# Two key projections computed together from chunked transfers at the start of a cross-attention and FFN kernel

### What is the reference?

```python
def xattn(hidden, ctx, mask, bias, ln_weight, w_q, w_k, w_v, w_out):   # 32 heads of 128
    xn = rmsnorm(hidden) * ln_weight
    h_q, h_k, h_v = heads(xn @ w_q.T), heads(ctx @ w_k.T), heads(ctx @ w_v.T)   # weights 4096 x 512
    score = einsum('bqhd,bkhd->bhqk', h_q, h_k) + bias
    score = where(mask, softmax(where(mask, score, -inf)), 0.0)
    return hidden + einsum('bhqk,bkhd->bqhd', score, h_v).reshape(b, lq, 4096) @ w_out.T

def ffn(x, Wg, Wu, Wd, ag, au, ad):                                    # 512 -> 1376 -> 512
    return ((silu((x @ Wg.T) * ag) * ((x @ Wu.T) * au)) @ Wd.T) * ad

x = x + xattn(layernorm(x), ctx, mask, ...)
x = x + ffn(layernorm(x), ...)
```

### Which lines change?

k0 and k1 are laid out in four chunks of the contraction, each holding the rows of both items (512 KB). Four transfers bring them: the first with ctx (256 KB) in front, the third with x, the per-row factors and the mask in front. Both items, ctx and x now lie in one tile, `first`, whose places serve later as the buffers 0 and 1. TensorE multiplies chunk by chunk, k0's and then k1's products of each, into two banks; the four filler products between k0 and k1 are gone. The next loads into buffers 0 and 1 both wait for the end of the pair. The two fill tables are other ones.

```diff
-SECOND_PRODUCTS = 4
...
-FIRST_LOADS = 2
+PAIR = 2
...
+PAIR_WIDTH = PAIR * D
+CTX_AT = 0
+PAIR_AT = [DC * S, DC * S + PAIR_WIDTH, DC * S + 2 * PAIR_WIDTH + XW, DC * S + 3 * PAIR_WIDTH + XW]
+X_AT = DC * S + 2 * PAIR_WIDTH
+FIRST = DC * S + XW + DC * PAIR_WIDTH
+BEGIN = [range(CTX_AT, PAIR_AT[1]), range(PAIR_AT[1], X_AT), range(X_AT, PAIR_AT[3]), range(PAIR_AT[3], FIRST)]
+WITH_CTX, WITH_X = 0, 2
...
-HI_FILL = [0, 0, 0, 2, 2, 0, 3, 0, 1, 0, 2, 2, 0, 1, 1, 1, 1, 0, 2, 0, 2, 2, 2, 0, 0, 2, 0, 2, 2, 2, 0, 1, 1, 0, 2,
-           2, 0, 2, 0, 0, 3, 0, 1, 3, 0, 2, 1, 0, 2, 0, 2, 1, 1, 2, 2, 4, 4, 2, 2, 4, 0, 0]
-LO_FILL = [0, 0, 0, 2, 2, 4, 2, 2, 0, 4, 2, 4, 2, 2, 4, 0, 1, 3, 5, 1, 2, 2, 2, 5, 1, 2, 1, 1, 1, 2, 3, 2, 1, 2, 2,
-           1, 2, 3, 0, 1]
...
+HI_FILL = [0, 0, 0, 1, 3, 1, 1, 2, 0, 0, 2, 2, 0, 0, 2, 0, 2, 1, 1, 0, 2, 2, 1, 0, 1, 2, 1, 3, 0, 2, 0, 0, 4, 0, 0,
+           0, 1, 1, 2, 1, 3, 0, 0, 3, 0, 0, 3, 0, 2, 0, 2, 0, 4, 0, 2, 4, 4, 0, 4, 0, 4, 0]
+LO_FILL = [0, 0, 0, 2, 2, 2, 4, 2, 0, 4, 2, 5, 1, 2, 4, 0, 1, 3, 4, 0, 4, 3, 1, 4, 2, 2, 1, 1, 1, 2, 3, 1, 3, 2, 0,
+           2, 1, 1, 3, 1]
...
-        raw = [sb(f"raw{i}", [P, DC * D]) for i in range(RAW)]
+        first = sb("first", [P, FIRST])
+        raw = [first[:, PAIR_AT[c]:PAIR_AT[c] + DC * D] for c in range(0, DC, DC // PAIR)]
+        raw += [sb(f"raw{i}", [P, DC * D]) for i in range(PAIR, RAW)]
...
-        ctx_raw = sb("ctx_raw", [P, DC, S])
-        x_row = sb("x_row", [P, XW])
+        ctx_raw = first[:, CTX_AT:DC * S].rearrange("p (c n) -> p c n", n=S)
+        x_row = first[:, X_AT:X_AT + XW]
...
-        begin_in = [sem(f"begin_in{n}") for n in range(FIRST_LOADS)]
+        begin_in = [sem(f"begin_in{n}") for n in range(DC)]
         w_in = [sem(f"w_in{i}") for i in range(RAW)]
-        x_in, ctx_in, ag_in, ad_in = (sem(n) for n in ("x_in", "ctx_in", "ag_in", "ad_in"))
+        ag_in, ad_in = (sem(n) for n in ("ag_in", "ad_in"))
...
-            return 16 * len(range(i, 0, -RAW)) + (16 if i == len(ITEMS) - 1 else 0)
+            return 16 * len(range(i, PAIR - 1, -RAW)) + (16 if i == len(ITEMS) - 1 else 0)
...
-                return wo[n] if kind == "o" else {"q": wq, "k": wk, "v": wv}[kind][n - (kind == "k")]
+                return wo[n] if kind == "o" else {"q": wq, "k": wk, "v": wv}[kind][n - PAIR * (kind == "k")]
...
                 if i >= RAW:
-                    before = ITEMS[i - RAW]
+                    before = ITEMS[max(i - RAW, PAIR - 1)]
                     if before in WHOLE:
                         sp.wait_ge(item_done, done(before))
                     else:
                         sp.wait_ge(lo_ready, made_by(before, len(pieces(before)) - 1))
-                if i == 0:
-                    width = DC * D // FIRST_LOADS
-                    for part in range(FIRST_LOADS):
-                        sp.dma_start(raw[0][:, part * width:(part + 1) * width], w_begin[part]).then_inc(begin_in[part], 16)
-                    return
...
-            sp.dma_start(ctx_raw[:, :, :], ctxt).then_inc(ctx_in, 16)
-            load(0)
-            sp.dma_start(x_row[:, :], x).then_inc(x_in, 16)
-            for i in range(1, len(ITEMS)):
+            for part, source_of in enumerate([begin, pairs[0], begin_x, pairs[1]]):
+                cols = BEGIN[part]
+                sp.dma_start(first[:, cols.start:cols.stop], source_of).then_inc(begin_in[part], 16)
+            for i in range(PAIR, len(ITEMS)):
...
-            act.wait_ge(ctx_in, 16)
+            act.wait_ge(begin_in[WITH_CTX], 16)
...
-            dve.wait_ge(x_in, 16)
+            dve.wait_ge(begin_in[WITH_X], 16)
...
+                if item in ITEMS[0:PAIR]:
+                    if item == ITEMS[0]:
+                        first_pair()
+                    return
...
-                    pe.wait_ge(ctx_in, 16)
+                    pe.wait_ge(begin_in[WITH_CTX], 16)
...
+            def first_pair():
+
+                for c in range(DC):
+                    pe.wait_ge(begin_in[c], 16)
+                    for n in range(PAIR):
+                        dst = TURNED_BANK[ITEMS[n]]
+                        for h in range(HG):
+                            start = PAIR_AT[c] + n * D + h * DH
+                            mm = pe.matmul(dst[:, h * S:(h + 1) * S], first[:, start:start + DH], ctx_raw[:, c, :],
+                                           start=c == 0 and h == 0, stop=c == DC - 1 and h == HG - 1, skip_group_check=True)
+                        if c == DC - 1:
+                            mm.then_inc(item_done, 1)
+
             def turned_products(item):
 
-                kind, g = item
                 dst = TURNED_BANK[item]
-                if kind == "q":
-                    pe.wait_ge(x_whole, 1)
-                else:
-                    pe.wait_ge(ctx_in, 16)
+                pe.wait_ge(x_whole, 1)
                 for c in range(DC):
-                    moving = x_turned_whole[:, c * S:(c + 1) * S] if kind == "q" else ctx_raw[:, c, :]
-                    if item == ITEMS[0]:
-                        if c % (DC // FIRST_LOADS) == 0:
-                            pe.wait_ge(begin_in[c * FIRST_LOADS // DC], 16)
-                    elif c == 0:
+                    if c == 0:
                         pe.wait_ge(w_in[INDEX[item] % RAW], loaded(INDEX[item]))
                     for h in range(HG):
-                        mm = pe.matmul(dst[:, h * S:(h + 1) * S], chunk_of(raw, item, c, range(h * DH, (h + 1) * DH)), moving,
+                        mm = pe.matmul(dst[:, h * S:(h + 1) * S], chunk_of(raw, item, c, range(h * DH, (h + 1) * DH)),
+                                       x_turned_whole[:, c * S:(c + 1) * S],
                                        start=c == 0 and h == 0, stop=c == DC - 1 and h == HG - 1, skip_group_check=True)
                 mm.then_inc(item_done, 1)
...
-                if (kind, n) == ITEMS[1]:
-                    keep_running(SECOND_PRODUCTS)
...
+    first_k = a("L0_xattn_w_k")[0:PAIR * GW].reshape(PAIR, GW, DC, P).transpose(2, 3, 0, 1).reshape(DC, P, PAIR_WIDTH)
...
-        "w_begin": a("L0_xattn_w_k")[0:GW].reshape(GW, FIRST_LOADS, DC // FIRST_LOADS, P).transpose(1, 3, 2, 0)
-                                          .reshape(FIRST_LOADS, P, DC // FIRST_LOADS * GW),
+        "pairs": first_k[1::2],
...
-        "in_x": np.concatenate([x[b], per_row, np.ascontiguousarray(mask[b]).view(np.float32)], axis=1),
-        "in_ctxt": np.ascontiguousarray(ctxt[b].reshape(S, DC, P).transpose(2, 1, 0)),
+        "in_begin": np.concatenate([ctxt[b].reshape(S, DC, P).transpose(2, 1, 0).reshape(P, DC * S), first_k[WITH_CTX]], axis=1),
+        "in_begin_x": np.concatenate([x[b], per_row, np.ascontiguousarray(mask[b]).view(np.float32), first_k[WITH_X]], axis=1),
```

More of the change, by code:

```diff
@@ L92, in rows_of @@
     return LAST_ROWS if item[0] == "d" and FB[item[1]][0] + chunk == FC - 1 else P
-def loads(item):
-    return FIRST_LOADS if item == ITEMS[0] else 1
 def pieces(item):
@@ L113, in made_by, with program @@
     return QUEUE.index((item, piece)) + 1
-HI_FILL = [0, 0, 0, 2, 2, 0, 3, 0, 1, 0, 2, 2, 0, 1, 1, 1, 1, 0, 2, 0, 2, 2, 2, 0, 0, 2, 0, 2, 2, 2, 0, 1, 1, 0, 2,
-           2, 0, 2, 0, 0, 3, 0, 1, 3, 0, 2, 1, 0, 2, 0, 2, 1, 1, 2, 2, 4, 4, 2, 2, 4, 0, 0]
-LO_FILL = [0, 0, 0, 2, 2, 4, 2, 2, 0, 4, 2, 4, 2, 2, 4, 0, 1, 3, 5, 1, 2, 2, 2, 5, 1, 2, 1, 1, 1, 2, 3, 2, 1, 2, 2,
-           1, 2, 3, 0, 1]
-def program(nc, x, ctxt, bias, w_begin, wq, wk, wv, wo, wgu, wgu_last, wd, wd_last, wd_end, ag, ad, out):
+HI_FILL = [0, 0, 0, 1, 3, 1, 1, 2, 0, 0, 2, 2, 0, 0, 2, 0, 2, 1, 1, 0, 2, 2, 1, 0, 1, 2, 1, 3, 0, 2, 0, 0, 4, 0, 0,
+           0, 1, 1, 2, 1, 3, 0, 0, 3, 0, 0, 3, 0, 2, 0, 2, 0, 4, 0, 2, 4, 4, 0, 4, 0, 4, 0]
+LO_FILL = [0, 0, 0, 2, 2, 2, 4, 2, 0, 4, 2, 5, 1, 2, 4, 0, 1, 3, 4, 0, 4, 3, 1, 4, 2, 2, 1, 1, 1, 2, 3, 1, 3, 2, 0,
+           2, 1, 1, 3, 1]
+def program(nc, begin, begin_x, bias, pairs, wq, wk, wv, wo, wgu, wgu_last, wd, wd_last, wd_end, ag, ad, out):
     f32 = mybir.dt.float32
@@ L454, in _ @@
                         act.wait_ge(x_turned, 1)
-                        act.wait_ge(x_in, 16)
+                        act.wait_ge(begin_in[WITH_X], 16)
                         for c in range(DC):
@@ L986 @@
         "bias": a("L0_xattn_position_bias").reshape(G, HG, S, S).transpose(0, 2, 1, 3).reshape(G, S, HG * S),
-        "w_begin": a("L0_xattn_w_k")[0:GW].reshape(GW, FIRST_LOADS, DC // FIRST_LOADS, P).transpose(1, 3, 2, 0)
-                                          .reshape(FIRST_LOADS, P, DC // FIRST_LOADS * GW),
+        "pairs": first_k[1::2],
         "wq": by_group(a("L0_xattn_w_q")),
-        "wk": by_group(a("L0_xattn_w_k"))[1:],
+        "wk": by_group(a("L0_xattn_w_k"))[PAIR:],
         "wv": by_group(a("L0_xattn_w_v")),
```

### Where does the old version spend its time?

How to read it: one execution, slowest core, us unless ns; L and a number is a source line. 1 busy time by engine, 2 the same in 40 slices (tenths; PEclk the granted TensorE clock), 3 DMA queues, 4 the chain that set the end, 5 groups by cost and what they waited for, 6 DMA issues and landing times.

```text
span 157.3 us, 2285 instructions; the slowest of 8 cores (156.0 to 157.3 us)
## 1 busy us (share of the span) xinstructions
PE 150.6 (96%) x817; PEld 128.6 (82%) x817; DVE 126.9 (81%) x154; ACT 118.3 (75%) x214; POOL 18.6 (12%) x24
## 2 busy tenths in 40 slices
PE   6499999999999999999999999999999999999993
PEld 6399959888888888888888888898887877889872
DVE  0121047998998999996989997999997899999993
ACT  3101037999899999995899998999999849977620
POOL 1014005003300050030501100003000005100000
PEclk9999999999999999999999999999999999999999
DMA  6899999999999999999999999999999999997001
GB/s 99 238 291 296 342 336 345 325 339 343 308 365 323 354 325 340 314 319 347 363 306 315 335 323 362 344 296 350 329 346 309 304 307 316 343 222 200 14 0 67
DMA packets 8185, 46.01 MB, mean 292 GB/s; under 512 B 912, under 2 KB 1168, under 8 KB 3440
## 3 DMA queue, kind: packets, MB, share of 16 engines
q1 hardware_dynamic: 8176, 45.89, 91.1%
HBM read 45.62 MB, written 0.26 MB: 292 GB/s over the span
## 4 chain that ended last, share of the span: by engine, by line
PE 79%; DVE 8%; ACT 6%; DMA 4%; issue 1%; SPq 0%; ACTq 0%
PE bank L723 52%; PE bank L809 9%; DVE w_lo L533 5%; PE bank L894 4%; DMA raw<-in_w_begin 4%; PE bank L884 3%; PE bank L916 3%; ACT w_hi L378 2%; PE bank L784 2%; PE bank L903 2%; PE bank L845 2%; PE bank L931 1%; ACT nrm L414 1%; DVE negmax L553 1%; ACT pr L414 1%
## 5 line engine op out<-in xcount | busy, mean ns | idle before, releaser
L533 DVE TENSOR_TENSOR w_lo<-raw,w_hi 128x1024 fp32r<-128x1024 f32 (+1 forms) x68 | 81.8, 1240 | 6.9 <-ACT w_hi L378 6.7
L378 ACT ACTIVATE w_hi<-raw 128x1024 fp32r<-128x1024 f32 (+1 forms) x68 | 67.3, 1039 | 0.6 <-DMA raw<-in_wq 0.4
L723 PE MATMUL bank<-w_hi,cT_hi 128*128 128x512 f32 x56 | 22.9, 409 | 0.0
L343 POOL TENSOR_TENSOR bias<-bias,maskadd 128x512 f32<-128x512 f32 x8 | 13.3, 1664 | 80.5 <-DMA bias<-in_bias 80.5
L723 PE MATMUL bank<-w_hi,cT_lo 128*128 128x512 f32 x56 | 22.0, 392 | 0.0
L723 PE MATMUL bank<-w_hi,xT_hi 128*128 128x512 f32 (+1 forms) x52 | 20.5, 394 | 0.0
L723 PE MATMUL bank<-w_hi,xT_lo 128*128 128x512 f32 (+1 forms) x52 | 19.3, 381 | 0.0
L723 PE MATMUL bank<-w_lo,cT_hi 128*128 128x512 f32 x56 | 15.2, 391 | 0.0
L723 PE MATMUL bank<-w_hi,at_hi 128*128 128x512 f32 x36 | 14.7, 408 | 0.2 <-ACT at_hi L432 0.2
L723 PE MATMUL bank<-w_lo,xT_hi 128*128 128x512 f32 (+1 forms) x52 | 14.1, 380 | 0.0
L723 PE MATMUL bank<-w_lo,at_hi 128*128 128x512 f32 x36 | 13.8, 396 | 0.0
(11 more groups left out here) (94 smaller groups left out, 219.4 us busy)
## 6 DMA issues: line engine op xcount, KB each, us to landing
raw<-in_wv SPq DMA_DIRECT2D x8, 1024.0 KB, 21.3
raw<-in_wq SPq DMA_DIRECT2D x8, 1024.0 KB, 22.1
raw<-in_wo SPq DMA_DIRECT2D x8, 1024.0 KB, 22.3
raw<-in_wk SPq DMA_DIRECT2D x7, 1024.0 KB, 22.5
raw<-in_wgu SPq DMA_DIRECT2D x4, 1024.0 KB, 21.4
bias<-in_bias SPq DMA_DIRECT2D x8, 256.0 KB, 22.8
raw<-in_wd SPq DMA_DIRECT2D x2, 1024.0 KB, 20.6
raw<-in_wgu_last SPq DMA_DIRECT2D x2, 704.0 KB, 22.1
```

Source lines behind the costliest of these rows:

```text
L343: pool.tensor_tensor(bm[g % BIAS][:, :, :], bm[g % BIAS][:, :, :], maskadd[:, :, :].broadcast_to([P, HG, S]), ALU.add).then_inc(bm_ready, 1)
L378: act.activation(part_of(w_hi, item, piece), part_of(raw, item, piece), ACT.Copy, scale=scale)\
L533: dve.tensor_tensor(part_of(w_lo, item, piece), part_of(raw, item, piece), part_of(w_hi, item, piece), ALU.subtract).then_inc(lo_ready, 1)
L723: return pe.matmul(dst, stationary[part][0:rows, c, :], chunk_of(ring, item, c, cols), start=first, stop=last)
```

### What were the times without the change?

| | |
|---|---|
| median of 3 runs | 159.07 us (158.6 to 159.19) |
| profiled execution, its own time | 160.29 us |
| its span, slowest core (0) | 157.3 us (cores 156.0 to 157.3) |
| TensorE busy | 150.6 us, 96% |
| VectorE busy | 126.9 us, 81% |
| ScalarE busy | 118.3 us, 75% |
| HBM read | 45.62 MB, 292 GB/s over the span |
| first 12 us: mean rate, in 3.9 us slices | 99, 238, 291 GB/s |
| 1 MB item, issue to landing | 21 to 23 us |
| chain, whole span | PE 79%, DVE 8%, ACT 6%, DMA 4% |
| chain, 100 to 157 us | PE L723 45.8%, DVE w_lo L533 12.8%, ACT w_hi L378 6.8% |

### Faster or slower?

The kernel needs nearly the same time, 0.4% less.

| | before | after |
|---|---|---|
| median of 20 runs each, one chip | 159.25 us | 158.52 us |
| ratio, 95% interval | | 0.996 (0.9942 to 0.9978), 0.64 us of 159.25 |
| span of the slowest core, profiled execution | 157.3 us | 156.3 us |
| mean span of the eight cores, same executions | 156.8 us | 155.7 us |
| TensorE busy | 150.6 us, 96% | 147.5 us, 94% |

What follows compares the result with a forecast made beforehand. The prediction took TensorE to set the pace where the change acts: 159.07 us, less 0.6 us kept of the filler's 0.9 us, less 0.3 us for an earlier first transfer, gives 158.2 us; range 157.3 to 159.4 us in 8 of 10.

Steps and rivals of the forecast that it cites:

- Faster by over 0.5%: Outcome class for the whole kernel's time, given a chance of 0.5; within 0.5% had 0.36, slower 0.14.
- a lead of 0.9 us when the pair is done: End of k0 and k1 on TensorE: near 17.9 us instead of 18.8 us, with the filler taken out.
- The filler between k0 and k1 costs 0.89 us on the path: Between k0 and k1 TensorE runs without a gap, so taking out the filler there removes 0.89 us.
- each chunk would be there before TensorE: Chunks of k0 and k1, at 230 to 300 GB/s, land before their products start at 7.6, 11.0, 14.4 and 16.1 us.
- the slow pace: TensorE's pace in k0, 211 ns a recorded product against 112 ns in k1; a chunk takes 3.4 us at it.
- 0.3 us for a first transfer that lands earlier: At the kernel's start, two small issues are merged, the first transfer lands earlier: 0.3 us gained.
- TensorE sets the pace where the change acts: From 7.60 us the chain runs through TensorE's products without a gap; TensorE is busy 96% of the span.
- x comes later at no cost, the queue doesn't run dry: x lands up to 2 us later, its rows are read only at 18.66 us; buffer 0 comes free 3.5 us later, harmlessly.
- Two thirds of the lead are kept: Of 0.9 us, 0.6 us reaches the end, as ScalarE and VectorE are 93 to 96% busy from 40 to 120 us.
- the bytes ahead of v1 stay as they are: Weight splitting starts when v1 has landed, and the change leaves the bytes transferred ahead of v1 the same.
- The new table makes ScalarE idle and late: 159.6 us: One piece of v1 ahead of q0's copy idles ScalarE, 0.5 us late, to the end; slower had chance 0.14.

### Why the forecast time held while its reason did not

**The outcome and its main cause.** The change made the kernel 0.4% faster (158.52 against 159.25 us, ratio 0.996, 0.9942 to 0.9978). The main cause inside the cores' spans is the chunks of k0 and k1: their first transfer lands earlier, and TensorE multiplies what has landed where it had needed the whole of k1. x is turned at 15.0 instead of 17.3 us (means of the cores). With the chunks and both fill tables as before, the mean span of the cores fell from 156.34 to 156.11 us (standard error of the difference 0.04; ratio 0.9977, 0.9952 to 1.0001); with the filler left out and nothing else it did not fall (156.49 us). Of the new tables one entry helps and the others cost. With the chunks and only this entry, 1 piece of v1 instead of 2 ahead of q0's copy, the span fell by 0.37 us (ratio 0.9943, 0.9918 to 0.9967); with the chunks and all new entries by 0.11 us (0.9969); with all of them and no chunks it rose by 0.22 us (1.0025). The entry without the chunks gave 1.0004, the whole change with it undone 0.9995 (span 0.05 us longer). Its own share, some 0.15 us, is likely and not shown.

**A part of the gain lies outside the spans, and its cause is open.** The device time holds a part outside the longest core's span. In the executions with the filler between k0 and k1 it was 1.73 to 3.10 us (mean 2.05 to 2.22 by kernel and comparison); in 69 executions of the five kernels without it (the change itself among them), 1.75 to 1.86 us (mean 1.78 to 1.82); with four such products put elsewhere, 1.74 to 2.11 us. When the whole change was measured again, its mean time fell by 0.41 us, and 0.34 us of that was this part. The kernel before with the filler left out shows it as well (2.05 to 1.80 us), so as far as these runs tell it goes with the filler, not with the chunks. The forecast had no such term.

**The time and the range.** Forecast were 158.2 us and 157.3 to 159.4 us, measured 158.52 us. The gain forecast was 0.9 us; measured was 0.64 us by the ratio. "Faster by over 0.5%" had the highest chance; it came out within 0.5%. That the sum came so near is in part luck. It had a lead of 0.9 us when the pair is done, at 17.9 instead of 18.8 us; the pair was done at 15.2 instead of 17.5 us (means), a lead of 2.3 us. It had two thirds of its lead kept; of the 2.3 us, 1.1 us was left at the end between these two profiled executions, but in the mean of many, when the whole change was measured again, the spans were only 0.11 us shorter. And it lacked the part outside the spans.

**"The filler between k0 and k1 costs 0.89 us on the path": wrong.** This is the step that failed. The kernel before with the filler left out took as long as with it (1.0008, 0.9969 to 1.0046), and its cores' spans were no shorter (156.49 against 156.34 us). The forecast read one core, the slowest, where k0 began at 7.60 us and ended at 14.35 us, when k1 had landed. On core 1 k0 and the filler were over by 12.7 us and k1's first product waited for its transfer to 13.27 us; cores 3 and 5 waited too. Taken out, the filler leaves waits for k1 on seven of eight cores (0.66 to 3.18 us), and behind the two of 2.17 and 3.18 us TensorE ran k1 at a granted clock of 0.50. What the change takes away is the need to have all of k1 before its first product: from the first product to the turn of x it is 10.1 to 10.6 us in the four profiles without chunks and 8.9 to 9.4 us in the seven with them (means of the cores). That each chunk would be there before TensorE is wrong too, since the pair ran faster than at the slow pace that the forecast gave it: TensorE waited for chunks for 0.6 us in the mean.

**"0.3 us for a first transfer that lands earlier": right in kind.** The first product starts at 5.9 to 6.4 us (means of the cores) in the seven profiles with chunks and at 6.6 to 7.2 us in the four without. No run has the merged first transfer without the chunks, so how much of it reaches the end is not shown.

**"TensorE sets the pace where the change acts": wrong for much of the stretch.** What TensorE gains has to pass ScalarE. In the kernel before, on two of eight cores the first scores hang on v1's landing, two splits of 1 us and the copy of q0: on core 1 ScalarE starts the splits at 23.36 us, as v1 lands, and copies q0 at 25.27 us, while q0 was done by 24.4 us. With the chunks and the old tables this is so on all eight: q0 was ready 1.2 us earlier and its copy began only 0.3 us earlier. ScalarE takes its work in the order of the program. The Trainium skill (TensorE: Matmul & The Clock Gate, the table of specifications at its head) lists ScalarE's queue as strictly first in, first out; by that rule the copy can't pass the second piece, and the trace agrees: it starts as that piece ends, at 25.27 us.

**"x comes later at no cost, the queue doesn't run dry": right.** x's statistics start at 10.87 instead of 9.69 us on core 1, and its turn at 14.87 us still follows the pair without a gap; the DMA share of core 1 is 0.97 to 1.02 from 5.5 to 33 us.

**"Two thirds of the lead are kept": the right kind of step, for another reason.** The lead is taken back by landings, not by a busy ScalarE later on. Mean of the cores in the profiled execution, TensorE is 2.3 us ahead at the turn of x, 1.5 us at v0 and at the first scores, 0.8 us at k2, and then keeps it to the end (1.1 us). The steps down are the waits for v0 (0.3 to 1.4 us on seven of eight cores) and for q1 (27.6 us on the slowest core, 14% of the chain): after the change k2 starts 5.0 to 5.1 us behind the first split of q1 on six of eight cores, before it on three, and later behind it on the others. In a second execution of the same kernel q1 was split at 27.46 instead of 26.76 us, and at k2 0.18 us of lead was left. The forecast had said that the bytes ahead of v1 stay as they are. The Trainium skill (DMA: Bandwidth & Descriptors, "Queues, rings and completion order") says that a DMA engine takes the descriptors of a ring in order; by that, v1 and q1, both issued by 6.1 us behind the same bytes, don't land sooner for a TensorE that is ready sooner, and the traces agree within what the transfers vary: v1's split starts at 23.1 us before and at 22.4 and 23.0 us in two executions after.

A delay of 0.9 us put into TensorE cost some 0.6 to 0.7 us ahead of v0 (ratio 1.0006) and 0.4 to 0.5 us ahead of v1 (0.9994), against 0.996 and 0.9969 without one. So TensorE is not free there; that the delay ahead of v0, which moved v0 by 0.2 us only, cost this much is not explained.

**"The new table makes ScalarE idle and late: 159.6 us": not by that path.** ScalarE does idle there, 0.41 us on core 1 ahead of q0's copy, and this entry more likely gains than costs. But the other new entries have a price: with them the span was 0.26 us longer than with the one entry alone (standard error 0.09). From v7 to g0 five of six executions with the new tables took 15.6 to 16.0 us, where those with the old ones took 15.3 to 15.5 us; on the core that was followed there, VectorE's splits stand in the chain between the last softmax and the last values. That this is where the whole price arises is likely and not shown.

### What carries over to other kernels?

A filler or a wait on one core's path says little for eight cores that start up to 2.5 us apart: read the same rows on several cores before it goes into a sum. Before a lead of an engine is counted, follow it to the next thing that it hands to another engine, and look at what stands ahead of it in that engine's order: here, with the chunks alone, 1.2 us of lead at q0 became 0.3 us at its copy. And look at a change of half a microsecond in many executions, for the landings of one and the same kernel moved k2 by 0.6 us between two. A transfer in smaller parts pays only until the next whole transfer in the same queue is waited for.

### What did the runs show of the hardware that was not expected?

Products at the start run at one of two paces, and the time of the change differs from core to core by microseconds, with a granted clock of 1.00 in the row at both. Windows of 1 us on TensorE, core 0 of the kernel before and then core 3 of the kernel after (length, busy time and records, granted clock, DMA share, GB/s):

```profile
11.00:12.00 1.00, 1.00 (x7) 1.00 0.95 319
12.00:13.00 1.00, 1.00 (x6) 1.00 1.21 320
13.00:14.00 1.00, 1.00 (x8) 1.00 0.74 254
14.00:15.00 1.00, 1.00 (x12) 1.00 0.93 287
```

```profile
7.00:8.00 1.00, 1.00 (x12) 1.00 0.95 273
8.00:9.00 1.00, 1.00 (x10) 1.00 1.12 323
```

Core 0 has 6 to 8 records a microsecond until 14 us and 12 behind, core 3 of the kernel after 10 to 12 from 7 us on, wherever it doesn't wait. On core 3 of the kernel before the granted clock reads 0.50 (1.2 GHz) from 9 to 12 us, at 6 to 7 records a microsecond:

```profile
10.00:11.00 1.00, 1.00 (x7) 0.50 0.96 295
```

So the slow pace is that of the lower level, even where the row says 1.00. The forecast had taken one core's pace for all: the pair's 64 records took 9.11 us on core 0 and, of core 3, each half 3.97 and 3.84 us. A filler can be worth its time here: without it, behind idle stretches of 2.17 and 3.18 us, the granted clock of cores 3 and 5 was 0.50 from 14 to 15 us, at 6 to 7 records a microsecond.
